# Gated cross-attention block on 8 cores: third context row on ScalarE's DMA queue, other PSUM banks for the first batch's keys

**Trace summary.** How to read it: one execution, slowest core, us unless ns; L and a number is a source line. 1 busy time by engine, 2 the same in 40 slices (tenths; PEclk the granted TensorE clock), 3 DMA queues, 4 the chain that set the end, 5 groups by cost and what they waited for, 6 DMA issues and landing times.

```text
span 173.9 us, 3530 instructions; the slowest of 8 cores (172.8 to 173.9 us)
## 1 busy us (share of the span) xinstructions
PE 165.8 (95%) x1312; PEld 141.0 (81%) x1312; DVE 107.1 (62%) x260; ACT 108.7 (62%) x237; POOL 72.4 (42%) x90
## 2 busy tenths in 40 slices
PE   6599999999999999999999899999999999999983
PEld 6468879967777777788767679869999999999982
DVE  2499663532766554355484584536899898985552
ACT  3183998355987697876465574555866867734340
POOL 2077857802798869999263333148000000000000
PEclk9999999999999999999999999999999999999999
DMA  3899260068004910000000000089999000000001
GB/s 67 256 312 303 41 229 0 0 189 326 0 0 127 339 48 0 4 0 0 0 4 0 4 2 0 0 270 291 294 314 357 10 4 0 0 4 0 4 0 53
DMA packets 3969, 16.74 MB, mean 96 GB/s; under 512 B 582, under 2 KB 1390, under 8 KB 3184
## 3 DMA queue, kind: packets, MB, share of 16 engines
q1 hardware_dynamic: 3942, 16.50, 30.1%
q10 hardware_dynamic: 10, 0.02, 0.1%
HBM read 16.29 MB, written 0.23 MB: 95 GB/s over the span
## 4 chain that ended last, share of the span: by engine, by line
PE 90%; DMA 3%; ACT 2%; DVE 2%; issue 1%; SPq 0%
PE bank L424 18%; PE bank L425 17%; PE bank L426 17%; PE bank L560 8%; PE bank L603 8%; PE bank L577 8%; PE bank L476 4%; PE bank L485 4%; PE bank L468 4%; DMA ctx_raw<-in_ctx 3%; PE bank L439 1%; PE bank L768 1%; PE bank L766 1%; SPq L376 0%; PE bank L718 0%
## 5 line engine op out<-in xcount | busy, mean ns | idle before, releaser
L1122 DVE TENSOR_REDUCE nmax<-bank 112x1 f32<-112x487 f32 x32 | 19.8, 660 | 20.0 <-PE bank L560 19.9
L1443 POOL TENSOR_SCALAR prob<-prob,rinv 112x487 f32<-112x487 f32 x32 | 21.7, 694 | 23.7 <-DVE rinv L1129 23.7
L857 ACT ACTIVATE prob<-bank,nmax 112x487 f32<-112x487 f32 x32 | 21.1, 664 | 12.3 <-DVE nmax L1122 12.3
L425 PE MATMUL bank<-xnT_h,w_l 128*128 128x224 f32 (+1 forms) x94 | 25.7, 274 | 0.0
L426 PE MATMUL bank<-xnT_l,w_h 128*128 128x224 f32 (+1 forms) x94 | 25.7, 273 | 0.0
L424 PE MATMUL bank<-xnT_h,w_h 128*128 128x224 f32 (+1 forms) x94 | 25.7, 273 | 0.0
L1478 POOL TENSOR_TENSOR w_l<-raw,w_h 128x360 fp32r<-128x360 f32 x24 | 22.4, 966 | 5.3 <-ACT w_h L885 5.3
L1002 ACT ACTIVATE sl<-bank 128x224 f32<-128x224 f32 (+1 forms) x26 | 9.3, 356 | 17.3 <-PE bank L426 17.1
L426 PEld LDWEIGHTS bank<-xnT_l,w_h 128*128 128x128 f32 (+1 forms) x94 | 17.9, 190 | 0.0
L424 PEld LDWEIGHTS bank<-xnT_h,w_h 128*128 128x128 f32 (+1 forms) x94 | 17.8, 189 | 0.0
L425 PEld LDWEIGHTS bank<-xnT_h,w_l 128*128 128x128 f32 (+1 forms) x94 | 17.8, 189 | 0.0
(11 more groups left out here) (150 smaller groups left out, 411.8 us busy)
## 6 DMA issues: line engine op xcount, KB each, us to landing
raw<-in_experts SPq DMA_DIRECT2D x5, 1392.0 KB, 8.8
raw<-in_experts SPq DMA_DIRECT2D x5, 768.0 KB, 10.8
wq<-in_wq SPq DMA_DIRECT2D x1, 1024.0 KB, 10.6
raw<-in_wv SPq DMA_DIRECT2D x2, 512.0 KB, 11.4
raw<-in_wo SPq DMA_DIRECT2D x2, 512.0 KB, 6.1
raw<-in_wk SPq DMA_DIRECT2D x3, 256.0 KB, 5.7
ctx_raw<-in_ctx SPq DMA_DIRECT2D x3, 120.0 KB, 2.3
ctx_raw<-in_ctx SPq DMA_DIRECT2D x1, 360.0 KB
```

What stands on the lines that cost most here:

```text
L425: pe.matmul(out_ap, s_lo, m_hi, start=False, stop=False)
L857: act.activation(prob[:, n % 4, 0:SK], score_banks(b, j)[u][0:L, 0:SK], ACT.Exp, bias=nmax[:, n:n + 1], accum_out=rsum[:, n:n + 1]).then_i ...
L1122: dve.tensor_reduce(nmax[:, n:n + 1], score_banks(b, j)[u][0:L, 0:SK], AX.X, ALU.max, negate=True).then_inc(maxed, 1)
L1443: pool.tensor_scalar(prob[:, n % 4, 0:SK], prob[:, n % 4, 0:SK], rinv[:, n:n + 1], 1.0, ALU.mult, ALU.mult).then_inc(normed, 1)
```

**Timings so far.**

| | before |
|---|---|
| median of 3 runs | 175.92 us (175.3 to 176.52) |
| profiled execution, its own time | 175.71 us |
| its span (slowest core, 6) | 173.9 us |
| spans of all cores | 172.8 to 173.9 us |
| PE busy | 165.8 us (95%) |
| DVE, ACT, POOL busy | 107.1, 108.7, 72.4 us |
| chain that ended last | PE 90%, DMA 3%, ACT 2%, DVE 2% |

**Reference program.**

```python
xn = _layernorm(x, ln1_w, ln1_b)               # context, 375 x 256
ln = _layernorm(latents, ln2_w, ln2_b)         # 112 x 256
q = ln @ Wq
kv = jnp.concatenate([xn, ln], axis=-2) @ Wkv  # 487 rows
k, v = jnp.split(kv, 2, axis=-1)
w = softmax(einsum('bhld,bhsd->bhls', q * scale, k * scale))
return einsum('bhls,bhsd->bhld', w, v)... @ Wo
x = x + tanh(g_xattn) * attention
x = x + tanh(g_ffn) * ffn(layernorm(x))   # 4 experts, top 2, and a shared one
```

**Change tried.** SyncE issues only two of the first element's three context rows; ScalarE issues the third, behind its own short transfer. The first batch's key products 2 and 3 go into `bT` (banks 2 and 3, in which the second context is turned later), products 4 and 5 into `bS` (banks 0 and 1). The waits follow the banks: the second context's turning waits for four key remainders, and the first value products for five and six. One of the 13 warm-up products is dropped.

```diff
-WARM = (13, 3)
+WARM = (12, 3)
...
         def k_bank(b, j):
             if b == 0:
-                return (bank[4:6] + bS + bank[6:8])[j % 6]
+                return (bank[4:6] + bT + bS)[j % 6]
             return bank[4 + (j % 2 if j < HP else 0)]
...
-            for r in range(CT):
+            for r in range(CT - 1):
                 sp.dma_start(ctx_raw[0:SR - ODD, 0, r, :],
                              ctx_in[0, 0:CT * (SR - ODD), :].rearrange("(p r) d -> p r d", r=CT)
                              [:, r, :]).then_inc(ctx_row[r], 16)
...
             def turn_rows(b):
 
+                if b == 1:
+                    pe.wait_ge(k_lo_done, 4)
...
                 if b == 0 and j >= 6:
                     pe.wait_ge(k_lo_done, j - 5)
-                elif b == 0 and j >= 2:
-
-
-                    pe.wait_ge(val_act if j in (2, 5) else val_dve, 1)
+                elif b == 0 and j >= 4:
+
+
+                    pe.wait_ge(val_act if j == 4 else val_dve, 1)
...
-                if b == 0 and n % KT < 2:
-
-                    pe.wait_ge(k_lo_done, n + 3 if n < KT else n + 1)
+                if b == 0 and n < 2:
+
+                    pe.wait_ge(k_lo_done, n + 5)
+                elif b == 0 and n % KT < 2:
+
+                    pe.wait_ge(kv_lo_pool, 1)
                 elif b == 0:
                     pe.wait_ge(v_out, n - 1)
...
             act.dma_start(ctx_raw[SR - ODD:SR, 0, :, :], ctx_in[0, CT * (SR - ODD):CT * SR, :]
                           .rearrange("(p r) d -> p r d", r=CT)).then_inc(ctx_loaded[0], 16)
+            act.dma_start(ctx_raw[0:SR - ODD, 0, CT - 1, :],
+                          ctx_in[0, 0:CT * (SR - ODD), :].rearrange("(p r) d -> p r d", r=CT)
+                          [:, CT - 1, :]).then_inc(ctx_row[CT - 1], 16)
             act.wait_ge(const_set, 8)
```

**Predicted.** TensorE, nearly always busy after the first 20 us, was taken as the bound. Earlier start plus removed wait won about 1.0 us, partly given back at the second context: net 0.5 us, 175.4 us, range 174.6 to 176.2.

**After the run.** The edit cost 10.9% of the run time.

The changed kernel takes 194.7 us (median of 6, 194.5 to 195.3) against 175.54 us (175.29 to 176.52): ratio 1.1086, 95% interval 1.1029 to 1.1143. It is 11% slower.

What follows compares the result with a forecast made beforehand.

Steps and rivals of the forecast that it cites:

- The wait of 0.28 us: Before the third key product: it no longer waits for ScalarE to read the latents out of its bank, 0.28 us won.
- everything behind it unchanged: After the second context's transposes start at about 19.6 us, not 20.13, all later work was to keep its course.
- The earlier start, by 0.5 to 0.9 us: First transposes: with the third context row issued earlier, on ScalarE's queue, they start 0.5 to 0.9 us sooner.
- The new wait for the fourth key remainder: Before the second context's transposes: only 0.17 us is free; loads gain some 0.4 us, so 20.13 becomes about 19.6.
- The net gain of 0.5 us: Whole kernel: of about 1.0 us won early, 0.5 us remains after the second context's transposes wait.
- The way to a slower time, late weights at 176.6 us: Shared engines land first two rows or later weights 0.5 us or more late; second transposes pass 20.6 us: 176.6 us.
- One warm-up product less saves nothing by itself: Before the first transposes: dropping it makes room for their earlier start, but TensorE waits there, so no time of its own.

**Why the prediction was wrong.**

The forecast was 175.4 us, no change within 1%; the kernel took 194.7 us, 11% more. The main cause is the granted clock: on four or six of the eight cores TensorE's clock falls to 0.81 of 2.4 GHz about 4.0 to 4.5 us into the first key products and stays there until some 18 us from the end, so that a step of two products takes 0.50 us in place of 0.44, and the span is 192.5 us in place of 173. It falls because TensorE no longer waits 0.28 us between the second and the third key product. With this one wait put back into the changed kernel, and banks, queue and warm-up as changed, no core fell in this way in any of 18 executions on two chips and the medians were 175.14 and 175.43 us; beside it on one chip the changed kernel fell in 6 of 6, at 194.15 us. One of the 18 (197.72 us) had lower clocks of another pattern, 0.82 to 0.90 over cores 4 to 7, as the kernel before had in one of 54 (201.34 us).

Point by point:

- The wait of 0.28 us counted as pure gain, with "everything behind it unchanged". This is the step that failed. The prediction names no clock anywhere and so took the 1.00 of the kernel before as given. Taken away, the wait cost 19 us.
- The earlier start, by 0.5 to 0.9 us. On the core that was slowest before, the first transposes came 1.37 us sooner (8.25 to 6.88 us); on six others they came 0.4 to 1.1 us sooner, and on core 2 0.14 us later. Key products started up to 1.20 us sooner (10.46 to 9.26 us), but on core 4 0.85 us later, at 10.31 us: VectorE waited 0.80 us there for `wk_first`, the load with the scales of the layer norm and the first key weights. The row on ScalarE's queue alone, in the kernel before, took 175.26 us, ratio 0.9988 (0.9962 to 1.0013): no gain that can be measured.
- The new wait for the fourth key remainder ahead of the second context's turning, which would then start at about 19.6 us. The wait is there, 0.19 to 0.35 us, on all four cores that kept their clock, so the mechanism was right. Its size was not: on core 6 the loads behind the context rows were issued 0.77 us earlier (the latents at 1.64 us, 2.41 before) where 0.4 to 0.7 was forecast, the value weights' copy began 0.81 us earlier (17.73 to 16.92 us) where some 0.4 was, and the turning started at 19.20 us.
- The net gain of 0.5 us. It did not show even where the clock held: cores 4 to 7 of the profiled changed kernel took 172.5 to 173.8 us, 172.8 to 173.9 before, and with the wait put back the ratios were 0.9986 (0.9969 to 1.0003) and 1.0008 (0.998 to 1.0036).
- The way to a slower time, late weights at 176.6 us. It didn't come about on core 6, where the second turning started at 19.20 us, and the real way was not among those considered.
- One warm-up product less saves nothing by itself. No run took it away from the kernel before alone; it is not needed for the fall either: with 13 products the changed kernel fell in 9 of 9, at 194.53 us.

How much of this is shown: with queue, banks and warm-up as changed, this fall came only where the break inside the run of key products was missing. The three changes do not bring it while the break is there (0 of 18), and without the break neither the row's queue nor the warm-up product is needed for it: with the row back on SyncE's queue 5 of 6 executions fell, at 194.79 us. A later start does not prevent it: with the whole block delayed by a wait of 0.97 to 1.07 us ahead of it, unbroken, 9 of 9 fell, at 195.08 us. How long the break must be, and whether one elsewhere in the block would do, no run shows. What limits the clock was not measured. The Trainium skill, TensorE: Matmul & The Clock Gate, section Seeing it yourself, tells of a limiter on peak current that takes a die to 13/16 of 2.4 GHz when a third core of it runs dense matmuls, and holds it while the load lasts. The level agrees (0.81). That it lasts agrees in part: it lasted about 160 us, but the clock was back at 1.00 at 175 us, with TensorE busy all the time until 185 us. That more than two dense cores on a die are enough does not agree: the kernel before, which keeps all eight as dense but for that break, took 174.85 to 177.01 us in 53 of 54 executions. Nor is it always a whole die here: in one execution of the changed kernel only cores 2 and 3 fell. Why a pair falls and its neighbour doesn't stays open; the start times don't tell (cores 2 and 3 at 9.34 and 9.37 us fell, cores 0 and 1 at 9.52 and 9.56 us did not). So does why the same kernel fell in 2 of 10 executions on one chip and in 9 of 9 on another.

**What to carry to other kernels.**

A short wait of TensorE in the first dense stretch of a kernel on all cores may be what keeps its clock; closing it cost 11% here, so after such a change look at the granted clock of all cores and at several executions ahead of anything else. Where nearly every time is high and only some cores are long at a lower clock, it may be an effect of the change and must not be left out as a disturbance: compare the share of executions, and put the suspected break back alone. A chip on which the fall is rare can hide it (175.38 us here for a kernel that took 194.53 us elsewhere), so variants are to be compared side by side on one chip.

**What the hardware showed that was not expected.**

- A level of 0.81 between 0.50 and 1.00, reached within half a microsecond (1.00 at 13.5 us, 0.81 at 14) and held for about 160 us, then given back at 174 us with TensorE still busy. Products of 488 columns got slower by 0.50 / 0.44 = 1.14, less than 1 / 0.81 = 1.23.
- At 0.84 mean the cores fell in pairs of neighbours, two, four or six at a time, never one alone.
- The other edge lies close by. In the profiled execution of the kernel before with the new banks alone, core 4 idled 2.20 us ahead of its first transposes, and its clock went down to 0.50, which is 1.2 GHz, until past 11 us; that core's span was about 1 us longer (174.6 us, the other seven 172.5 to 173.7). Its PE timeline and windows:

```profile
8.58 1.89 PE L441 MATMUL bank<-ident,rows 125*128 125x125 f32 x8 [2.20 <-DVE rows L1076]
10.26 1.51 PE L637 MATMUL bank<-ident 128*128 128x128 f32 x6
```

```profile
9.00:10.00 1.00, 1.00 (x7) 0.89 (x6) 0.72 (x3) 0.55 (x2) 0.01 (x1) 0.50 0.96 322
10.00:11.00 1.00, 1.00 (x7) 1.00 (x6) 0.87 (x2) 1.00 (x3) 1.00 (x1) 0.50 1.09 282
11.00:12.00 1.00, 1.00 (x6) 0.97 (x6) 0.97 (x3) 1.00 (x3) 0.75 (x2) 0.57 1.21 288
12.00:14.00 2.00, 2.00 (x11) 1.69 (x10) 1.74 (x3) 1.37 (x3) 2.00 (x2) 1.00 1.04 349
```

The length of that one wait does not decide it alone: in the kernel before, core 6 waited 2.05 us at the same place and kept 1.00, and in the changed kernel with the wait put back a core that waited 1.55 us fell to 0.50 (span 174.7 us). So idle time ahead of the first dense products can cost about 1 us, and no break within them cost 19.
